# Two attention layers and two FFNs: normalisation and the last sum moved from VectorE to POOL, and every engine's order rewritten

**Trace summary.** One profiled execution on the slowest core, in us unless ns is written; L12 is line 12 of the kernel. 1 busy time (PEld: TensorE's weight loads), 2 busy tenths in 40 slices (PEclk: granted clock), 3 DMA queues, 4 the chain that ended last, 5 costly groups with the idle time before them and its releaser, 6 DMA issues.

```text
span 531.8 us, 14053 instructions
## 1 busy us (share of the span) xinstructions
PE 453.0 (85%) x5240; PEld 384.4 (72%) x5240; DVE 413.8 (78%) x1004; ACT 300.6 (57%) x703; POOL 276.2 (52%) x357
## 2 busy tenths in 40 slices
PE   2489899898999898998999898998999998978842
PEld 2368788777787787877777787877777887867631
DVE  2326587979888898979889898979899897978744
ACT  3416293846647382846557382947556482835454
POOL 3114474646565564646475564637475565637240
PEclk9869899999999999999999999999999999997967
DMA  7511010010011101110001101010100100100000
GB/s 285 215 40 37 12 37 12 26 33 7 22 32 26 32 26 32 27 34 10 27 22 24 31 24 31 24 31 12 33 12 22 31 24 22 26 11 2 10 2 20
DMA packets 20411, 18.43 MB, mean 35 GB/s; under 512 B 5513, under 2 KB 19474, under 8 KB 19986
## 3 DMA queue, kind: packets, MB, share of 16 engines
q1 hardware_dynamic: 20370, 17.88, 11.0%
HBM read 12.70 MB, written 2.10 MB: 28 GB/s over the span
## 4 chain that ended last, share of the span: by engine, by line
DVE 42%; POOL 18%; issue 17%; PE 14%; DMA 3%; ACT 2%; SPq 2%; DVEq 1%; POOLq 0%; ACTq 0%
DVE acc L853 9%; POOL bm L448 5%; POOL act L469 4%; PE bank L1088 3%; POOL a_t L462 3%; DMA x<-in_x_dram 3%; DVE a_t L754 2%; DVE a_nm L760 2%; PE bank L1113 2%; DVE qc L868 2%; DVE rep L822 2%; PE bank L1118 2%; DVE a_stat L702 2%; POOL q_rstd L427 2%; DVE f_xn L717 2%
## 5 line engine op out<-in xcount | busy, mean ns | idle before, releaser
L462 POOL TENSOR_TENSOR a_t<-a_t,a_nm 128x512 f32<-128x512 f32 x64 | 65.8, 1040 | 35.9 <-DVE a_nm L760 33.8
L448 POOL TENSOR_TENSOR bm<-rel_sb,mask_neg 128x512 f32<-128x512 f32 x64 | 83.7, 1320 | 0.1
L1113 PE MATMUL bank<-f_xt,w_sb 128*128 128x128 f32 x576 | 79.0, 289 | 3.8 <-DVE a_t L731 3.8
L1113 PEld LDWEIGHTS bank<-f_xt,w_sb 128*128 128x128 f32 x576 | 70.7, 198 | 8.8 <-DVE a_t L731 6.1
L1118 PE MATMUL bank<-w_sb,h 128*128 128x256 f32 x288 | 67.3, 379 | 0.0
L853 DVE SCALAR_TENSOR_TENSOR acc<-bank,cfg,acc 128x256 f32<-128x256 f32 x112 | 54.0, 482 | 8.6 <-DVE acc L853 1.1
L1118 PEld LDWEIGHTS bank<-w_sb,h 128*128 128x128 f32 x288 | 53.5, 190 | 6.7
L521 ACT ACTIVATE f_xt<-bank 128x256 f32<-128x256 f32 x16 | 6.2, 385 | 68.7 <-PE bank L958 68.7
L754 DVE TENSOR_TENSOR a_t<-bank,bm 128x512 f32<-128x512 f32 x64 | 43.2, 677 | 0.2 <-PE bank L1036 0.2
L456 POOL TENSOR_TENSOR a_t<-a_t,a_nm 128x384 f32<-128x384 f32 x32 | 27.2, 850 | 30.2 <-DVE a_nm L741 30.1
L606 ACT ACTIVATE h<-bank,col 128x128 f32<-128x128 f32 x144 | 40.6, 377 | 2.5 <-PE bank L1113 2.3
(11 more groups left out here) (131 smaller groups left out, 1012.9 us busy)
## 6 DMA issues: line engine op xcount, KB each, us to landing
a_ctx<-in_ctxT_dram SPq DMA_DIRECT2D x32, 128.0 KB, 2.1
a_vb<-a_v SPq DMA_DIRECT2D x96, 25.5 KB, 1.9
w_sb<-in_weights_dram SPq DMA_DIRECT2D x1, 2304.0 KB, 12.5
x<-in_x_dram SPq DMA_DIRECT2D x16, 128.0 KB, 2.1
out_dram<-y SPq DMA_DIRECT2D x16, 128.0 KB, 1.7
w_sb<-in_weights_dram SPq DMA_DIRECT2D x2, 512.0 KB, 6.7
rel_sb<-in_rel_dram SPq DMA_DIRECT2D x1, 1024.0 KB, 13.1
w_sb<-in_weights_dram SPq DMA_DIRECT2D x1, 1024.0 KB, 15.2
```

The lines of the kernel that those rows point to most:

```text
L448: g.tensor_tensor(bm[:, UH * u:UH * (u + 1), :], rel_sb[:, UH * u:UH * (u + 1), :], mask_neg[:, None, :].to_broadcast([P, UH, S]), ALU.add ...
L462: g.tensor_tensor(A1.t[:, u, :, :], A1.t[:, u, :, :], A1.nm[:, UH * u:UH * (u + 1), None].to_broadcast([P, UH, S]), ALU.add).then_inc(A1.s ...
L1113: n = t.matmul(o, wslice(off, k, 0, HID, HID), FN.xt[:, k, :], start=(k == 0), stop=(k == KC - 1))
```

**Timings so far.**

| quantity | before |
|---|---|
| time, median of 3 (lowest to highest) | 532.73 us (532.4 to 532.85) |
| the profiled execution: its own time, its span | 533.61 us, 531.8 us |
| TensorE busy, matmuls | 453.0 us (85%), 5240 |
| TensorE weight loads busy | 384.4 us (72%) |
| VectorE busy, instructions | 413.8 us (78%), 1004 |
| ScalarE busy, instructions | 300.6 us (57%), 703 |
| POOL busy, instructions | 276.2 us (52%), 357 |
| mean granted TensorE clock | 0.962 of full |

**Task.**

```python
x = x + tanh(g_xattn[0]) * L0_xattn(layernorm(x), ctx)   # 16 heads of 16, each query sees the last 16 keys
x = x + tanh(g_ffn[0]) * L0_ffn(layernorm(x))            # 1 shared + 8 routed experts of 128, top 2 of 8
x = x + tanh(g_xattn[1]) * L1_xattn(layernorm(x), ctx)   # 16 heads, all 128 keys, relative bias, mask
x = x + tanh(g_ffn[1]) * L1_ffn(layernorm(x))            # rows and columns rounded to int8 levels, 256x256 product

def L0_ffn(X):
    shared = silu(X @ sW1 + sb1) @ sW2 + sb2
    activation = sqrt(softplus(X @ routing_W.T + expert_bias))
    combine = top 2 of activation, zero elsewhere
    y[e] = silu(X @ rW1[e] + rb1[e]) @ rW2[e] + rb2[e]    # all 8 experts are computed for every row
    return shared + sum_e combine[:, e] * y[e]
```

**Patch.** The normalisation `(x - mean) * rstd` of all four layers goes from a VectorE operation with a broadcast operand to a POOL `tensor_scalar` with two column scalars. The last sum goes to POOL, with its gate folded into the column scales of the last product once. The gate of the first FFN is multiplied once into its second weights and biases on VectorE (`gated_weights`, in step 1), so that the gated copy `cfg` of the routing weights goes, and the shared sum is a plain addition. Two rounding steps of the softplus go to POOL. The lists of all five engines and the PSUM banks of all products are chosen anew, and the waits of TensorE for free banks follow them. The diff, cut; the left-out parts are waits for banks, the order of SyncE's transfers and the declarations:

```diff
-        N_T = {A0.norm: bank[7], FN: bank[7], A1.norm: bank[6]}
-        QK0, V0, QK1, V1 = bank[0], bank[6], bank[2], bank[0]
-        S0, T0, AV0 = (bank[0], bank[4], bank[2], bank[3]), (bank[6], bank[1]), bank[5]
-        S1 = (bank[6], bank[3], bank[2], bank[5])
-        T1 = (bank[5], bank[0], bank[7], bank[0])
-        OA, OG = bank[2], bank[3]
-        O_T = (bank[5], bank[2])
-        Y0, Y1 = bank[4], bank[3]
-        LG, GT, YS = bank[4], bank[4], bank[6]
-        HID_ = (bank[1], bank[7], bank[3])
-        YE = (bank[2], bank[1], bank[3], bank[4])
-        QT, QM = bank[5], bank[0]
-        RHS_T, RHS_S = bank[1], bank[2]
+        N_T = {A0.norm: bank[3], FN: bank[4], A1.norm: bank[5]}
+        QK0, V0, QK1, V1 = bank[6], bank[7], bank[0], bank[1]
+        S0, T0, AV0 = (bank[2], bank[0], bank[3], bank[0]), (bank[5], bank[3]), bank[7]
+        S1 = (bank[3], bank[6], bank[5], bank[4])
+        T1 = (bank[0], bank[1], bank[0], bank[6])
+        OA, OG = bank[1], bank[7]
+        O_T = (bank[6], bank[4])
+        Y0, Y1 = bank[1], bank[1]
+        LG, GT, YS = bank[4], bank[1], bank[1]
+        HID_ = (bank[1], bank[7], bank[2])
+        YE = (bank[3], bank[6], bank[2], bank[4])
+        QT, QM = bank[6], bank[4]
+        RHS_T, RHS_S = bank[0], bank[1]
...
+            def normalise(b, par, N):
+
+                if N is A0.norm:
+                    upto(pool, A0.norm.xt_ready, b - 1)
+                    upto(pool, A0.norm.rstd_ready, b)
+                if N is FN:
+                    upto(pool, FN.rstd_ready, b)
+                if N is A1.norm:
+                    upto(pool, A1.norm.rstd_ready, b)
+                if N is QN:
+                    upto(pool, QN.rstd_ready, b)
+                apart(pool)
+                g.tensor_scalar(N.xn[:, :], source(par, N)[:, :], N.mv[:, 0:1], N.rstd[:, 0:1], ALU.subtract,
+                                ALU.mult).then_inc(N.xn_ready, 1)
...
+            def final(b, par):
+
+                upto(pool, qy_ready, b)
+                n = dma_nth(b, par) - 16
+                if type(n) is not int or n > 0:
+                    pool.wait_ge(y_out[par], n)
+                g.tensor_tensor(y_sb[par][:, :], qy[:, :], x3[:, :], ALU.add).then_inc(y_ready, 1)
+
+            def rounding(b, par):
+
+                upto(pool, lex_ready, b)
+                apart(pool)
+                g.tensor_scalar(kept[:, :], lex[:, :], 1.0, 1.0, ALU.add, ALU.subtract).then_inc(kept_ready, 1)
+                upto(pool, kept_ready, b)
+                g.tensor_tensor(lost[:, :], lex[:, :], kept[:, :], ALU.subtract).then_inc(lost_ready, 1)
+
...
             def step(s, par):
-                at(s, par, 3, bias_mask, 2)
-                at(s, par, 3, bias_mask, 3)
+                at(s, par, 0, rstd, A0.norm)
+                at(s, par, 4, normalise, QN)
+                at(s, par, 2, rounding)
+                at(s, par, 2, activation_root)
                 at(s, par, 3, subtract1, 0)
+                at(s, par, 2, mask_values)
+                at(s, par, 0, normalise, A0.norm)
                 at(s, par, 3, subtract1, 1)
-                at(s, par, 2, activation_root)
                 at(s, par, 3, subtract1, 2)
+                at(s, par, 1, subtract0, 0)
+                at(s, par, 1, subtract0, 1)
                 at(s, par, 3, subtract1, 3)
-                at(s, par, 1, subtract0, 0)
-                at(s, par, 2, mask_values)
-                at(s, par, 1, subtract0, 1)
                 at(s, par, 2, bias_mask, 0)
-                at(s, par, 0, rstd, A0.norm)
+                at(s, par, 2, bias_mask, 1)
+                at(s, par, 2, bias_mask, 2)
                 at(s, par, 2, rstd, A1.norm)
-                at(s, par, 1, add_bo)
+                at(s, par, 2, normalise, A1.norm)
+                at(s, par, 2, bias_mask, 3)
+                at(s, par, 0, add_bo)
+                at(s, par, 4, final)
+                at(s, par, 1, rstd, FN)
+                at(s, par, 1, normalise, FN)
                 at(s, par, 3, rstd, QN)
-                at(s, par, 2, bias_mask, 1)
-                at(s, par, 1, rstd, FN)
...
             def step(s, par):
-                at(s, par, 3, exps1, 1)
-                silu_table()
-                at(s, par, 2, silus, 0)
-                at(s, par, 2, silus, 1)
-                at(s, par, 2, cft_out)
                 at(s, par, 3, pt_out1, 0)
+                at(s, par, 3, exps1, 3)
+                at(s, par, 1, pt_out0, 0)
                 at(s, par, 3, pt_out1, 1)
-                at(s, par, 2, silus, 2)
-                exp_and_log_table()
-                at(s, par, 3, exps1, 2)
-                at(s, par, 3, exps1, 3)
-                at(s, par, 1, exps0, 0)
+                at(s, par, 1, pt_out0, 1)
                 at(s, par, 3, pt_out1, 2)
                 at(s, par, 3, pt_out1, 3)
-                at(s, par, 1, exps0, 1)
                 at(s, par, 3, oc_out)
-                at(s, par, 4, qt_out)
-                at(s, par, 1, pt_out0, 0)
-                at(s, par, 1, pt_out0, 1)
+                at(s, par, 1, ot_out, A0)
+                at(s, par, 0, xt_out, A0.norm)
                 at(s, par, 3, ot_out, A1)
                 at(s, par, 2, xt_out, A1.norm)
-                at(s, par, 1, ot_out, A0)
-                at(s, par, 0, xt_out, A0.norm)
+                at(s, par, 0, qk_out0)
+                at(s, par, 1, xt_out, FN)
                 at(s, par, 2, qk_out1)
+                at(s, par, 1, softplus_exp)
+                at(s, par, 1, softplus_log)
+                silu_table()
                 at(s, par, 2, v_out1)
-                at(s, par, 1, xt_out, FN)
-                at(s, par, 0, qk_out0)
-                at(s, par, 1, softplus_log)
+                at(s, par, 1, silus, 0)
+                at(s, par, 1, cft_out)
+                at(s, par, 1, silus, 1)
+                at(s, par, 1, silus, 2)
+                exp_and_log_table()
+                at(s, par, 3, qt_out)
                 at(s, par, 2, exps1, 0)
+                at(s, par, 2, exps1, 1)
+                at(s, par, 0, exps0, 0)
+                at(s, par, 0, exps0, 1)
+                at(s, par, 2, exps1, 2)
...
-                v.tensor_copy(rhs_sc[:, :], RHS_S[:, 0:D]).then_inc(r_q, 1)
+                v.tensor_scalar(rhs_sc[:, :], RHS_S[:, 0:D], gate[:, 3:4], None, ALU.mult).then_inc(r_q, 1)
...
-            def normalise(b, par, N):
-
-                if N is A0.norm:
-                    upto(dve, A0.norm.rstd_ready, b)
-                if N is FN:
-                    upto(dve, FN.rstd_ready, b)
-                if N is A1.norm:
-                    upto(dve, A1.norm.rstd_ready, b)
-                if N is QN:
-                    upto(dve, QN.rstd_ready, b)
-                v.scalar_tensor_tensor(out=N.xn[:, :], in0=source(par, N)[:, :], scalar=N.mv[:, 0:1],
-                                       in1=N.rstd[:, 0:1].to_broadcast([P, D]), op0=ALU.subtract,
-                                       op1=ALU.mult).then_inc(N.xn_ready, 1)
...
+            def gated_weights():
+
+                dve.wait_ge(wf_in, 16)
+                dve.wait_ge(b2_in, 16)
+                w2 = w_sb[:, 2 * ATT_W + W1_W:NW]
+                v.tensor_scalar(w2, w2, gate[:, 2:3], None, ALU.mult).then_inc(w2_set, 1)
+                v.tensor_scalar(b2_sb[:, :], b2_sb[:, :], gate[:, 2:3], None, ALU.mult).then_inc(w2_set, 1)
...
             def softplus(b, par):
 
                 upto(dve, lln_ready, b)
-                v.tensor_scalar(kept[:, :], lex[:, :], 1.0, 1.0, ALU.add, ALU.subtract).then_inc(kept_ready, 1)
+                upto(dve, lost_ready, b)
                 v.scalar_tensor_tensor(out=lmax[:, :], in0=lg[:, :], scalar=0.0, in1=lln[:, :], op0=ALU.max,
                                        op1=ALU.add).then_inc(lmax_ready, 1)
-                upto(dve, kept_ready, b)
-                v.tensor_tensor(lost[:, :], lex[:, :], kept[:, :], ALU.subtract).then_inc(lost_ready, 1)
...
-                upto(dve, cf_ready, b)
-                v.tensor_scalar(cfg[:, :], cf9[:, 0:E], gate[:, 2:3], None, ALU.mult).then_inc(cfg_ready, 1)
 
             def add_shared(b, par):
 
                 upto(dve, ym_ready, b, 5, 1)
-                v.scalar_tensor_tensor(out=acc[0][:, :], in0=YS[:, 0:D], scalar=gate[:, 2:3], in1=x1[par][:, :],
-                                       op0=ALU.mult, op1=ALU.add).then_inc(acc_ready, 1)
+                v.tensor_tensor(acc[0][:, :], YS[:, 0:D], x1[par][:, :], ALU.add).then_inc(acc_ready, 1)
...
-                                           in0=YE[j][:, (e % 2) * D:(e % 2 + 1) * D], scalar=cfg[:, e:e + 1],
+                                           in0=YE[j][:, (e % 2) * D:(e % 2 + 1) * D], scalar=cf9[:, e:e + 1],
...
-            def final(b, par):
+            def product(b, par):
 
                 upto(dve, qm_ready, b)
                 v.scalar_tensor_tensor(out=qy[:, :], in0=QM[:, 0:D], scalar=lsc[:, 0:1], in1=rhs_sc[:, :],
```

(177 more changed lines are left out.)

35 lines of the change are left out of this document (11 added, 24 removed).

**Predicted.** TensorE's 27.1 us of work per batch was taken as the bound, with only its idle time to gain. The sum was 532.7 - 21 + 1 = 513 us, range 497 to 532.

**After the run.** The edit saved 4.0% of the run time.

The kernel took 511.13 us (median of 4 runs, 509.8 to 512.54), before 532.57 us. The ratio is 0.960, with a 95% interval of 0.9583 to 0.9618. The profiled execution took 512.54 us, with a span of 510.4 us.

The account below looks back on a forecast made before the run.

Parts of the forecast that it names:

- TensorE sets the pace, and only its idle time is to be had: Steady state: TensorE works 27.1 us of each 29.5 us batch; moved VectorE work is worth only what it takes from 2.4 idle.
- The lighter VectorE fills TensorE's idle time: VectorE falls from 25.5 to about 20.5 us per batch; with the new order this removes 1.4 of TensorE's 2.4 idle.
- one term: New order and lighter VectorE together remove 1.4 us of TensorE's idle time per batch, 21 us over 15 batches.
- the right wait: TensorE's largest wait from 200 to 400 us, for the FFN normalisation, 18.4 us in all, handed over late by nearly full VectorE.
- The normalisations gain from the move: Moving four normalisations to POOL takes 4.2 us per batch off VectorE; POOL's 128x256 operations cost 0.73 us each.
- The prediction's rival: POOL's in-order queue makes TensorE wait 0.2 us longer at each of four normalisations, kernel 545 us; slower given 0.17.
- The last sum and the small operations: Moving the last sum takes 0.49 us per batch from VectorE, and four small operations go with it.
- The size: 1.4 us of idle time per batch over 15 batches: Of TensorE's 2.4 us idle per batch, 1.4 go, which is 21 us off the kernel.
- a floor: TensorE's own work per batch stays the same, so the batch can't go below 27.1 us.
- The one scaling of the second weights: Costs VectorE some 3 us near the start, of which 1 us is charged to the kernel.

**Why the time fell, and why the prediction's number held.**

**The main cause is the order, not the place of the operations.** With the new order and banks and every operation back where it was, the kernel took 514.9 us, 17.7 less than the 532.6 before. With all moves in the old order it took 547.8 us. And two swaps in the old lists gave 512.8 us: TensorE does the first attention's output product ahead of the second's query and key products, and VectorE takes the residual sum and the FFN's statistics ahead of the last layer's normalisation. In the old order that sum stood behind a normalisation which waited 1.10 us for POOL's root and took 1.48 us, and TensorE stood 1.2 us per batch for the FFN's normalisation. The swaps didn't shorten the chain from the product to the normalised rows (5.1 us before, 5.3 with them); they gave TensorE 6.0 us of other work to cover it, where it had 3.9. In the new order with every operation back a chain of 2.95 us stands against 4.9. With the swaps the wait was 0.5 us in seven batches, where it had been 8.3, and the period went from 29.7 to 28.3 us. The share of each swap wasn't measured, nor that of the banks in the new order; the two swaps kept the old banks.

**TensorE sets the pace, and only its idle time is to be had.** This step was right. TensorE was busy 91.4 us of 100 before and 95.1 after, with the same 5240 matmuls.

**The lighter VectorE fills TensorE's idle time.** This is the step that failed as the main cause. The prediction charged the new order and the lighter VectorE as one term. It named the right wait, the one for the FFN's normalisation, and put it down to a VectorE that is nearly full. It was late because of where the parts stood in VectorE's and TensorE's lists: with the two swaps VectorE had 88.5 us of work in 100, more than the 86.6 before, and the wait was gone. VectorE's share was 73 us of 100 after, as forecast (20.3 us per batch, forecast 20.5, with four small operations counted where there are three). With 337.9 us of work on VectorE instead of 413.8, in the old order, the kernel was 15.2 us slower.

**The normalisations gain from the move.** Wrong in sign. With the new order and them alone back on VectorE the kernel took 502.3 us, 8.8 less than the 511.1 after; with them alone moved in the old order it took 539.7, 7.2 more than before. Three things were missed. POOL needs 1.23 us for one and not the 0.73 us of its sum of that shape, so it got 22.8 us of work per batch (82.3% of 27.76) and not 21. The 1.3 to 1.5 us on VectorE were a matter of position: the FFN's and the last layer's normalisations take 0.48 us there in the new order, while the attention's two rise from 0.69 to 0.98 on average, so the four come to 2.9 us per batch and not 4.2. And a normalisation on POOL holds up what follows on VectorE: the last layer's quantisation waited 0.71 us per batch for it, the softplus behind it came later, and TensorE waited 0.77 us per batch for the routing weights instead of 0.44. The prediction's rival, by which the kernel would have been slower, was a longer wait at each of the four normalisations. In the new order no such wait is left in the steady state; the cost comes through VectorE's queue, 0.3 us per batch, and hides in the order's gain. Over twelve periods that is 3.7 of the 9.8 us by which the two profiled executions differ. The largest part, 5.1 us, falls in the first 90 us, where TensorE's granted clock was also lower (0.66 against 1.00 from 40 to 50 us), and what share the clock has is open. In the old order the wait for the attention's normalisations did grow, from 0.4 to 1.2 us per batch, while the FFN's fell from 1.2 to 0.9, and the period grew by only 0.12 us; most of the loss came in the last steps.

**The last sum and the small operations.** In the new order these moves do help, and here the lighter VectorE has its share: with the normalisations on VectorE, putting the last sum back cost 7.9 us (502.3 to 510.2) and the gated copy and the rounding 4.6 more (to 514.9). So the change is 17.7 us from the order and 12.6 from these, less 8.8 for the normalisations, which is the 21.4 us measured. This split belongs to the new order. In the old order the same moves, as placed there, cost 8.0 us on top of the 7.2 for the normalisations (539.7 to 547.8), and VectorE waited 2.0 us per batch for the rounding on POOL.

**The size: 1.4 us of idle time per batch over 15 batches.** The 1.4 was an expectation, not worked out from rows. The sum came out near (513 forecast, 511.1 measured) with terms that are off, and that is in part luck: a loss of 8.8 us for the normalisations that it had as a gain, and the order's 17.7 us, which it didn't price apart, stand in it unseen. The period fell by 1.97 us: idle time by 1.2 (2.56 to 1.36) and TensorE's busy time by 0.8 (27.2 to 26.4), which the prediction took as a floor. Matmul ends are modelled, and a matmul behind a wait shows longer: the FFN's transposes take 0.44 us behind their wait and 0.38 without it. How much of the 0.8 that makes isn't shown. Against it stand 1.2 us at the start and 4.4 at the end that the sum didn't have. The one scaling of the second weights took 1.42 us, not 3, and nothing waited for it that a row shows.

**What to carry to other kernels.**

Where the pacing engine waits for another, look at two places before moving work off the other: at what stands ahead of the late operation in its list, here an operation with 1.1 us of waiting of its own, and at how much work the pacing engine has between its own product and the result it needs back, here 3.9 us against a chain of 5.1. Two swaps were worth nearly as much as the rewrite (19.8 of 21.4 us). When a change both moves work and reorders it, run each alone: a loss of 8.8 us was hidden under the order's gain, and the best kernel of this study, at 502.3 us, is the change without its first named part. Cost a moved operation by a row of the same form on the new engine, not by one of the same shape.

**What the runs showed of the hardware.**

POOL's `tensor_scalar` with two column scalars on 128x256 takes 1.23 us, its `tensor_tensor` of that size 0.73. The Trainium skill, GPSIMD Engine Reference, section Engine selection, sends elementwise work to VectorE and calls one-input operations on GpSimd roughly line-rate. The first is borne out (0.48 us on VectorE); for this one-input form the measurement differs, and it decides.

VectorE's normalisation reads two operands from SBUF. It takes 0.48 us where POOL is idle or starts later, and up to 1.49 us where one of POOL's bias sums started just ahead of it. The 1.48 us of the last layer's, which started at 326.45 in the kernel before, stand beside this one:

```profile
326.38 1.27 POOL L448 TENSOR_TENSOR bm<-rel_sb,mask_neg 128x512 f32<-128x512 f32 x1
```

VectorE's copy of two numbers per row took 1.03 us in the kernel after, in the same moment as one POOL operation (VectorE, then POOL):

```profile
324.28 1.03 DVE L850 COPY rep<-mx 128x2 f32<-128x2 f32 x1
```

```profile
324.25 1.04 POOL L486 TENSOR_TENSOR a_t<-a_t,a_nm 128x512 f32<-128x512 f32 x1 [0.69 <-DVE a_nm L783]
```

The two start within 0.03 us of each other and last almost equally long, where the same copy took 0.17 us at its shortest. The Trainium skill, GPSIMD Engine Reference, section Specifications, says that the two engines share their SBUF interfaces and contend when VectorE's instruction has two SBUF inputs or runs in a two-port mode; the trace agrees for the normalisation, with 0.48 us in one case and 1.48 in the other. It shows too that the price hangs on the moment: the FFN's normalisation took 1.33 us in the old order and 0.48 in the new one.
